# Layer 0's key and value projections: the first value job as a plain product, a second place for raw value weights, row work moved ahead

## Chip, cores and metric

One core of one Trainium2 chip. The metric is the device time of one execution in microseconds; the kernel before took 1749.66 us (median of 3 runs, 1747.58 to 1750.08).

## What is computed

Two gated layers on `x` (8 x 128 x 512) with a context `ctx_4096` (8 x 128 x 512): attention to the context and a feed-forward, twice. All of the change lies in the projections of the context to keys and values and in the norm of `x` that follows them:

```python
x = _rmsnorm(hidden_states, ln_weight)           # hidden_states = _layernorm(x)
h_k = (key_value_states @ w_k.T).reshape(b, lk, H, DH)   # 32 heads of 128
h_v = (key_value_states @ w_v.T).reshape(b, lk, H, DH)
k = (kv @ Wk).reshape(bsz, kv_len, KV_HEADS, HEAD_DIM)   # layer 1, context part
v = (kv @ Wv).reshape(bsz, kv_len, KV_HEADS, HEAD_DIM)
```

## The kernel before

Every fp32 product is made as three matmuls of a high and a low part (`hi*hi`, `hi*lo`, `lo*hi`). ScalarE rounds a raw tile to its high part (`kw_hi`, `vw_hi`, `t_hi`, `ct_hi`), VectorE subtracts that from the raw tile (`low_part`, line 1214: `kw_lo`, `vw_lo`, `t_lo`, `ct_lo`).

The projections are 40 **jobs** of about 10 us. Group `s` = 0 to 7 has four: keys, values, keys, values (k = 0 to 3). Then follow eight context jobs for layer 1, two (k = 4, 5) in each of the stages e = 0 to 3. A job (s, k) multiplies 2 x 2 blocks in Strassen's way with seven products in place of eight, in the order 1, 2, 6, 7, 5, 3, 4 (`product`, line 1908). Products 1 and 2 use blocks as they are (EARLY), 6, 7 and 5 need the sums S2, S3, S1 of weight blocks (MIDDLE) and the differences T2, T3, T1 of context blocks, and 3 and 4 need S4 and A22 (LAST) and T4. A keys product is 6 matmuls 512 wide, a values product 12 matmuls 256 wide. TensorE's order is `products_early` of a job, `products_last` of the job before, `products_middle` of the job. Only job (0, 0) is in plain form, with eight products (`first_products`, line 1929).

A value group has one weight tile: `vraw` is loaded by SyncE (`load_values_weight`, line 376) when VectorE has made all three low parts of the tile before (`vw_lo_done`, 3 counts a tile). The four sums S1, S3, S2, S4 overwrite or extend it: GpSimd makes them (`weight_sums`, line 596) for keys and for the value tiles of groups 0 to 8, VectorE (`value_sums`, line 1344) for the last three context tiles, 9 to 11. Key weights go through `kraw` in the same way. GpSimd takes them in the order values 0, keys 1, values 1, keys 2, and so on; it waits ahead of keys 1 until the low parts of T2, T3 and T1 are there.

Each engine runs an order that is written out by hand, and waits in that order:

- SyncE (line 415): per group, store values of the group before, load keys, store keys, load the next value tile, load keys, store values, store keys. In context stage e: store, load value tile `SG + e + 1`, store.
- ScalarE (line 832): high parts and the first copy of each output quarter from PSUM (`part1`, `part2`, `part4`, `quarter12`). `part4(s, 3)` stands behind `keys_late` and `values_weight(s + 1, EARLY)`.
- VectorE (line 1301): low parts and the second add of each quarter (`quarter11`, `quarter22`, `quarter21`).
- VectorE in the context stages (line 1354): between the adds also the last steps of unpacking the 4-bit codes (`unpack`, in groups 6 and 7), the row statistics of `x` (`row_stats`, line 1179: pairs 0 and 1 in stage 2 behind `quarter22(2, 4)`, pairs 2 and 3 behind `quarter22(2, 5)`) and the normed rows 0 to 2 (`normed_rows`, behind `quarter22(2, 5)` as well, ahead of the statistics). `scaled_rows` on ScalarE multiplies these rows by their root, at the end of stage 2.

The first job of values, (0, 1), waits on TensorE for `part1`, `part2` and `part4` of ScalarE like every other (`products_middle`, line 1969).

Of the kernel before, what the change touches and what calls it, by code (L numbers as in the profile page):

```python
# [58 lines left out]
def build(nc, x, ctx_t, mask, gates, wk0, wv0, wq0, w0, bias0, lnw, qweight, lut4, lut8, ffn0_bias, w1, qk_norm, ffn1_w, ffn1_bias, out):  # L59
    stack = ExitStack()  # L60
    with stack:
# [89 lines left out]
        FIRST_BANK = ((0, 1), (2, 6))  # L151
        EARLY, LATE = slice(A11, A12 + 1), slice(S2, A22 + 1)
# [175 lines left out]
        def nth(product, job):  # L328

            if isinstance(job, int) and job <= 0:  # L330
                return 4 if job == 0 else 0
            if isinstance(job, int) and job == 1 and product < 3:
                return 4 + product
            if isinstance(job, int) and job == LAST_JOB and product in (3, 4):
                return 7 * job + product
            return 7 * job + (-4, -3, 5, 6, 2, 0, 1)[product - 1]
# [30 lines left out]
        def _(sp):  # L367
# [8 lines left out]
            def load_values_weight(s):  # L376

                wait(sp, vw_lo_done, 3 * s)
                sp.dma_start(vraw[:, A22:, :, :], wv0[s, :, :, :, :]).then_inc(vraw_in, 16)
# [35 lines left out]
            def projections(s):  # L415
                first = isinstance(s, int) and s == 0
                last = isinstance(s, int) and s == SG - 1
                if not first:
                    store_values(s - 1, 1)
                load_keys_weight(2 * s + 1)  # L420
                if first:
                    for b in range(B):
                        load_rows(b)
                store_keys(s, 0)
                load_values_weight(s + 1)
                if not last:
                    load_keys_weight(2 * s + 2)
                store_values(s, 0)
                store_keys(s, 1)
# [25 lines left out]
            for e in range(EG):  # L455
                if e == 0:
                    store_values(SG - 1, 1)
                    sp.wait_ge(kw_lo_done, 2 * NG)
                    sp.dma_start(lnw_rows[:, :], lnw.to_broadcast([P, D])).then_inc(lnw_in, 16)
                    load_weight(0, 0)  # L460
                else:
                    store_context(e - 1, 1)
                if e < EG - 1:
                    load_values_weight(SG + e + 1)
                else:
# [103 lines left out]
        def _(pool):  # L569
# [172 lines left out]
        def _(act):  # L742
# [28 lines left out]
            def values_weight(v, part, product):  # L771

                if part == EARLY:
                    act.wait_ge(vraw_in, 16 * (v + 1))
                else:
                    act.wait_ge(vsum_done, 4 * (v + 1))
                wait(act, product_done, nth(product, before(v)))
                nc.scalar.activation(vw_hi[:, part, :, :], vraw[:, part, :, :], ACT.Copy).then_inc(vw_hi_done, 1)
# [43 lines left out]
            values_weight(0, EARLY, 2)  # L822
            difference_hi(T2)
            first_keys(0, 0)
            first_keys(0, 1)
            values_weight(0, MIDDLE, 5)
            difference_hi(T3)
            difference_hi(T1)
            first_keys(1, 0)
            first_keys(1, 1)  # L830

            def projections(s):
# [9 lines left out]
                part1(s, 1)  # L842
                if not first:
                    quarter12(s, 0)
                else:
                    difference_hi(T4)
                    values_weight(0, LAST, 4)
                    act.wait_ge(gate_in, 16)
                    nc.scalar.activation(tg[:, :], tg[:, :], ACT.Tanh).then_inc(tanh_done, 1)
                keys_early(2 * s + 1)  # L850
                part2(s, 1)
                keys_late(2 * s + 1)
                part4(s, 1)
                part1(s, 2)
                quarter12(s, 1)
# [12 lines left out]
            def context_projections(e):  # L868
# [20 lines left out]
                if e == EG - 2:  # L889
                    for b in range(3):  # L890
                        scaled_rows(b)
# [278 lines left out]
        def _(dve):  # L1170
# [53 lines left out]
            def values_weight_lo(v, part):  # L1224
                low_part(vw_lo[:, part, :, :], vraw[:, part, :, :], vw_hi[:, part, :, :], vw_hi_done,
                         3 * v + 1 + (EARLY, MIDDLE, LAST).index(part), vw_lo_done)
# [7 lines left out]
            def quarter11(s, k):  # L1234
                dve.wait_ge(product_done, nth(2, number(s, k)))
                dve.wait_ge(part1_done, number(s, k))
                nc.vector.tensor_tensor(job_out(k, 0, 0), job_out(k, 0, 0), job_bank(k, 1), ALU.add).then_inc(c11_done, 1)

            def quarter22(s, k):
                dve.wait_ge(product_done, nth(7, number(s, k)))  # L1240
                dve.wait_ge(part4_done, number(s, k))
                nc.vector.tensor_tensor(job_out(k, 1, 1), job_out(k, 1, 1), job_bank(k, 2), ALU.add).then_inc(c22_done, 1)

            def quarter21(s, k):
                dve.wait_ge(product_done, nth(4, number(s, k)))
                dve.wait_ge(part2_done, number(s, k))
# [11 lines left out]
            def unpack(plane, steps, packed=qw, scratch=unpacked, index=idx, link=link):  # L1258
# [10 lines left out]
                if "add" in steps:  # L1269
# [4 lines left out]
                      (SG - 1, 0): (2, "shift"), (SG - 1, 1): (2, "mask add"), (SG - 1, 2): (3, "shift"), (SG - 1, 3): (3, "mask add")}  # L1274
# [9 lines left out]
            dve.wait_ge(ctx_in[0], 16)  # L1284
            dve.wait_ge(ctx_in[1], 16)
            difference(T1, craw[:, 1, :, :], craw[:, 0, :, :])
            context_lo(1, 1, 4)
            dve.wait_ge(ctx_in[3], 16)
            dve.wait_ge(diff_done, 1)
            difference(T2, craw[:, 3, :, :], traw[:, T1, :, :])  # L1290
            values_weight_lo(0, EARLY)
            difference(T3, craw[:, 3, :, :], craw[:, 1, :, :])
            difference_lo(T2, 5)
            values_weight_lo(0, MIDDLE)
            difference_lo(T3, 6)
            difference_lo(T1, 7)
            dve.wait_ge(ctx_in[2], 16)
            dve.wait_ge(diff_done, 2)
            difference(T4, craw[:, 2, :, :], traw[:, T2, :, :])

            def projections(s):
# [8 lines left out]
                unpack_part(s, 0)  # L1310
                quarter11(s, 1)
                if not first:
                    quarter21(s, 0)
                else:
                    difference_lo(T4, 8)
                    values_weight_lo(0, LAST)
                keys_early_lo(2 * s + 1)
                keys_late_lo(2 * s + 1)
                quarter22(s, 1)
                unpack_part(s, 1)  # L1320
                quarter11(s, 2)
                quarter21(s, 1)
# [21 lines left out]
            def value_sums(v):  # L1344

                dve.wait_ge(vraw_in, 16 * (v + 1))
                nc.vector.tensor_tensor(vraw[:, S1, :, :], vraw[:, A21, :, :], vraw[:, A22, :, :], ALU.add).then_inc(vsum_done, 1)
                nc.vector.tensor_tensor(vraw[:, S3, :, :], vraw[:, A11, :, :], vraw[:, A21, :, :], ALU.subtract).then_inc(vsum_done, 1)
                dve.wait_ge(vsum_done, 4 * v + 2)
                nc.vector.tensor_tensor(vraw[:, S2, :, :], vraw[:, S1, :, :], vraw[:, A11, :, :], ALU.subtract).then_inc(vsum_done, 1)  # L1350
                dve.wait_ge(vsum_done, 4 * v + 3)
                nc.vector.tensor_tensor(vraw[:, S4, :, :], vraw[:, A12, :, :], vraw[:, S2, :, :], ALU.subtract).then_inc(vsum_done, 1)

            def context_projections(e):
# [5 lines left out]
                if e == 2:  # L1360
                    row_stats(0, 0)
                    row_stats(0, 1)
                if e == EG - 1:
                    transposed_lo(0, 0)
# [11 lines left out]
                if e == EG - 2:  # L1376
                    dve.wait_ge(lnw_in, 16)
                    for b in range(3):
                        normed_rows(0, b)
# [78 lines left out]
            def quarter11_of_queries(n, par):  # L1458
                dve.wait_ge(product_done, of_queries(2, n))
                dve.wait_ge(part1_done, query_job(n))  # L1460
# [3 lines left out]
            def quarter22_of_queries(n, par):  # L1464
                dve.wait_ge(product_done, of_queries(7, n))
                dve.wait_ge(part4_done, query_job(n))
# [3 lines left out]
            def quarter21_of_queries(n, par):  # L1470
                dve.wait_ge(product_done, of_queries(4, n))
                dve.wait_ge(part2_done, query_job(n))
# [399 lines left out]
        def _(pe):  # L1872
# [96 lines left out]
            def products_middle(s, k):  # L1969
                job = number(s, k)  # L1970
                first = isinstance(job, int) and job == 1
# [3 lines left out]
                pe.wait_ge(part1_done, job)  # L1975
# [7 lines left out]
                pe.wait_ge(part2_done, job)  # L1983
                product(5, k, 0, False).then_inc(product_done, 1)

            def products_last(s, k):
                job = number(s, k)
                weight_ready(s, k, 3)
                if isinstance(job, int) and job == 1:
                    pe.wait_ge(t_lo_done, 8)  # L1990
                pe.wait_ge(part4_done, job)
# [4 lines left out]
            def projections(s):  # L1996
                first = isinstance(s, int) and s == 0
                for k in range(1 if first else 0, 4):
# [3 lines left out]
                    elif not (first and k == 1):  # L2002
# [13 lines left out]
            first_products(1)  # L2016
            projections(0)
# [68 lines left out]
            def query_products(n, p):  # L2086
# [12 lines left out]
                if p == 1:  # L2099
# [3 lines left out]
                    pe.wait_ge(part1_done, job)  # L2103
# [3 lines left out]
                if p == 2:  # L2107
                    if first:
                        pe.wait_ge(t_lo_done, 11)
                    pe.wait_ge(part2_done, job)  # L2110
                    query_product(5, 0, False)
                if p == 3:
                    pe.wait_ge(part4_done, job)
# [330 lines left out]
```

## Time and profile before

| | |
|---|---|
| median of 3 runs | 1749.66 us |
| the profiled execution | 1750.18 us, of which the span is 1748.2 us |
| TensorE (PE) busy | 1677.6 us, 96% of the span |
| VectorE (DVE), ScalarE (ACT), GpSimd (POOL) busy | 1219.4, 990.3, 602.3 us |
| chain that ended last, by engine | PE 82%, DVE 9%, ACT 3%, issue 2%, DMA 2%, POOL 1% |
| mean granted clock of TensorE | 0.99 |

The profiled execution's span is the time from its first to its last instruction; 1.98 us lie around it. A row of the timeline gives start and duration in microseconds, engine, line, operation, output <- inputs, and in brackets the idle time ahead and what ended it. TensorE's matmuls overlap in their pipeline, so the distance between starts, not the duration, is what one costs. The clock is given as a share of full speed.

### The profile page before, as it was taken

Reading aid. Unit: us, or ns where it says so; the run is one execution under the profiler, and the core shown is the slowest. Engines: PE = TensorE matmul, PEld = TensorE weight load, DVE = VectorE, ACT = ScalarE, POOL = GpSimd, SP = SyncE. Lnnn points to the kernel's source line nnn. Section 1 sums busy time; section 2 is a strip of 40 time slices with the busy share of each in tenths; the row PEclk is TensorE's granted clock in tenths of the full one; section 3 lists DMA queues with packets and bytes.
Section 4 is the critical chain, followed back from the end, with each engine's and each line's share of the span. In section 5 each row is a group of like instructions: output and inputs, shape, how many; then the busy total and the mean of one; then the engine's idle time right before and its main releaser. Section 6 shows DMA issues by size and latency. Waiting matters only on the chain.

```text
span 1748.2 us, 30756 instructions
## 1 busy us (share of the span) xinstructions
PE 1677.6 (96%) x10179; PEld 1482.1 (85%) x10179; DVE 1219.4 (70%) x2261; ACT 990.3 (57%) x2524; POOL 602.3 (34%) x584
## 2 busy tenths in 40 slices
PE   7999999989899999999997799999999999999998
PEld 6999999988778888888875688888888888888887
DVE  6444447557787777777777876777677777777676
ACT  4344344335766777676664266666666666666663
POOL 4222223201344343433423433333333333333343
PEclk9999999999999999999999999999999999999999
DMA  6444344444223333333322011111111111111001
GB/s 232 154 156 156 144 172 152 172 136 151 88 94 101 107 111 108 110 97 122 97 86 87 26 50 36 49 37 48 36 45 36 37 47 36 48 36 33 19 7 49
DMA packets 80591, 153.31 MB, mean 88 GB/s; under 512 B 6544, under 2 KB 58128, under 8 KB 76944
## 3 DMA queue, kind: packets, MB, share of 16 engines
q1 hardware_dynamic: 80528, 152.50, 25.8%
q8 instruction: 36, 0.59, 0.1%
q14 instruction: 27, 0.22, 0.0%
HBM read 108.43 MB, written 44.04 MB: 87 GB/s over the span
## 4 chain that ended last, share of the span: by engine, by line
PE 82%; DVE 9%; ACT 3%; issue 2%; DMA 2%; POOL 1%; SPq 0%; DVEq 0%; ACTq 0%; POOLq 0%
PE bank L1925 20%; PE bank L1877 15%; PE bank L1879 14%; PE bank L1878 14%; PE bank L2082 7%; PE bank L2293 3%; PE bank L2137 2%; PE bank L2040 2%; PE bank L2319 2%; PE bank L2191 1%; DMA vraw<-wv 1%; PE bank L2028 1%; DVE qw_lo L1216 1%; DVE residual L1434 1%; DVE residual L1436 1%
## 5 line engine op out<-in xcount | busy, mean ns | idle before, releaser
L1877 PE MATMUL bank<-w_hi,xt_hi 128*128 (+2 forms) x512 | 178.0, 348 | 2.7 <-issue 1.2
L710 POOL TENSOR_TENSOR p<-p,rn 128x512 f32<-128x512 f32 x128 | 133.2, 1041 | 121.8 <-DVE rn L1755 118.6
L1879 PE MATMUL bank<-w_hi,xt_lo 128*128 (+2 forms) x512 | 172.6, 337 | 0.0
L1878 PE MATMUL bank<-w_lo,xt_hi 128*128 (+2 forms) x512 | 171.3, 335 | 0.0
L651 POOL TENSOR_TENSOR pr<-pr,rn 128x512 f32<-128x512 f32 x64 | 66.6, 1041 | 301.2 <-DVE rn L1444 301.2
L1098 ACT ACTIVATE p<-bank,nb,q_r 128x256 f32<-128x256 f32 x256 | 141.0, 562 | 6.5 <-DVE nb L1750 4.1
L580 POOL TENSOR_TENSOR q_r<-q_ms,half 128x4 f32<-128x4 f32 x64 | 64.4, 1007 | 191.2 <-DVE q_ms L1730 191.2
L977 ACT ACTIVATE pr<-sc,nmax 128x128 f32<-128x128 f32 x256 | 99.8, 391 | 50.1 <-DVE nmax L1429 50.1
L1877 PE MATMUL bank<-w0o_hi,ot_hi 128*128 128x512 f32 x256 | 107.5, 420 | 17.6 <-DVE residual L1436 17.6
L1925 PE MATMUL bank<-vw_hi,t_hi 128*128 128x256 f32 x384 | 109.9, 286 | 8.1 <-DVE vw_lo L1216 3.3
L1925 PE MATMUL bank<-vw_hi,t_lo 128*128 128x256 f32 x384 | 109.7, 286 | 0.0
L1925 PE MATMUL bank<-vw_lo,t_hi 128*128 128x256 f32 x384 | 109.7, 286 | 0.0
L580 POOL TENSOR_TENSOR k_r<-k_ms,half 128x2 f32<-128x2 f32 x64 | 56.9, 889 | 151.6 <-DVE k_ms L1709 151.6
L1877 PE MATMUL bank<-w_hi,ot_hi 128*128 (+1 forms) x256 | 106.1, 415 | 1.9 <-DVE ot_lo L1771 1.9
L1877 PEld LDWEIGHTS bank<-w_hi,xt_hi 128*128 128x128 f32 x512 | 96.1, 188 | 13.8 <-issue 2.7
L1879 PEld LDWEIGHTS bank<-w_hi,xt_lo 128*128 128x128 f32 x512 | 96.1, 188 | 11.5
L1878 PEld LDWEIGHTS bank<-w_lo,xt_hi 128*128 128x128 f32 x512 | 96.5, 188 | 10.6
L1114 ACT ACTIVATE ot_hi<-bank 128x512 fp32r<-128x512 f32 x64 | 38.3, 598 | 112.3 <-PE bank L1879 112.3
L1879 PE MATMUL bank<-w0o_hi,ot_lo 128*128 128x512 f32 x256 | 101.7, 397 | 0.0
L1878 PE MATMUL bank<-w0o_lo,ot_hi 128*128 128x512 f32 x256 | 101.6, 397 | 0.0
L1879 PE MATMUL bank<-w_hi,ot_lo 128*128 (+1 forms) x256 | 100.4, 392 | 0.0
L1878 PE MATMUL bank<-w_lo,ot_hi 128*128 (+1 forms) x256 | 99.9, 390 | 0.0
(267 smaller groups left out, 5534.1 us busy)
## 6 DMA issues: line engine op xcount, KB each, us to landing
stage<-w SPq DMA_DIRECT2D x35, 512.0 KB, 3.2
keys_of_layer<-kout SPq DMA_DIRECT2D x16, 1024.0 KB, 4.2
values_of_layer<-vout SPq DMA_DIRECT2D x16, 1024.0 KB, 4.8
kt<-keys_of_layer SPq DMA_DIRECT2D x64, 256.0 KB, 3.2
vs<-values_of_layer SPq DMA_DIRECT2D x64, 256.0 KB, 2.8
vraw<-wv SPq DMA_DIRECT2D x12, 1024.0 KB, 6.7
kraw<-wk SPq DMA_DIRECT2D x16, 512.0 KB, 5.2
stage0o<-w SPq DMA_DIRECT2D x16, 512.0 KB, 4.2
```

What stands on the lines that cost most here:

```text
L580: pool.tensor_tensor(dst, src, exponent, ALU.pow).then_inc(done, 1)
L651: pool.tensor_tensor(by4(pr), by4(pr), rn[:, :].unsqueeze(2).to_broadcast([P, 4, P]), ALU.mult).then_inc(norm_done, 1)
L710: pool.tensor_tensor(p1[:, half_p:half_p + 2, :], p1[:, half_p:half_p + 2, :], rn1[:, half_p:half_p + 2].unsqueeze(2).to_broadcast([P, 2, ...
L977: last_op = nc.scalar.activation(by4(pr)[:, a, :], by4(sc)[:, a, :], ACT.Exp, bias=nmax[:, a:a + 1], accum_out=ssum[:, a:a + 1])
L1098: last_op = nc.scalar.activation(p1[:, a, :], by2((S0B, S1B)[a // 2][:, :])[:, a % 2, :], ACT.Exp, bias=nb1[:, a:a + 1], scale=q_r[:, pari ...
L1114: nc.scalar.activation(ot1_hi[:, :], O1B[:, :], ACT.Copy).then_inc(ot1_hi_done, 1)
L1877: nc.tensor.matmul(out_ap, l_hi, r_hi, start=(c == 0), stop=False)
L1878: nc.tensor.matmul(out_ap, l_hi, r_lo, start=False, stop=False)
L1879: op = nc.tensor.matmul(out_ap, l_lo, r_hi, start=False, stop=(c == n - 1))
L1925: op = nc.tensor.matmul(out_ap, l, r, start=start, stop=False, skip_group_check=True)
L2082: op = nc.tensor.matmul(bank[which][:, :], l[:, a, c, :], r[:, c, :], start=start, stop=False, skip_group_check=True)
L2293: op = nc.tensor.transpose(by4((T0B, T1B)[kc][:, :])[:, a, :], p1[:, a, tok(kc)], ident[:, :])
```

## The change

The diff, cut to its core:

```diff
+        with ExitStack() as place:
+            place.enter_context(nc.sbuf_tensor("below_vraw_odd", [P, 4, 2, 512], fp32))
+            vraw_odd = place.enter_context(nc.sbuf_tensor("vraw_odd", [P, 8, 2, 256], fp32))
+        raw_values = lambda v: vraw_odd if isinstance(v, int) and v > SG and (v - SG) % 2 else vraw
             def load_values_weight(s):
+                if isinstance(s, int) and s == SG + 1:
+                    sp.wait_ge(t_lo_done, 8)
+                elif isinstance(s, int) and s > SG + 1:
+                    sp.wait_ge(vw_lo_done, 3 * (s - 1))
+                    sp.wait_ge(vraw_in, 16 * s)
+                else:
+                    wait(sp, vw_lo_done, 3 * s)
# SyncE, group 0: store_values(0, 0) ahead of load_values_weight(1); context stages:
                 if e == 0:
+                    load_values_weight(SG + 1)
                     store_values(SG - 1, 1)
...
-                if e < EG - 1:
-                    load_values_weight(SG + e + 1)
+                if e < EG - 2:
+                    load_values_weight(SG + e + 2)
# GpSimd
-            weight_sums(vraw, vraw_in, vsum_done, 0, 0)
-            pool.wait_ge(t_lo_done, 7)
+            pool.wait_ge(t_lo_done, 8)
                 weight_sums(kraw, kraw_in, ksum_done, 2 * s + 1, 2 * s)
+                if isinstance(s, int) and s == 0:
+                    weight_sums(vraw, vraw_in, vsum_done, 0, 0)
                 weight_sums(vraw, vraw_in, vsum_done, s + 1, s + 1)
# ScalarE, start: high parts of A22, A11, A12 and of A21 of value tile 0, then
...
+            first_values(0, 0)
+            difference_hi(T4)
...
+            keys_early(1)
+            first_values(0, 1)
+            first_values(1, 0)
+            keys_late(1)
+            first_values(1, 1)
# ScalarE, group 0
+                part1(s, 2)
...
+                    act.wait_ge(vsum_done, 4)
+                    act.wait_ge(product_done, 8)
+                    nc.scalar.activation(vw_hi[:, S2:S4 + 1, :, :], vraw[:, S2:S4 + 1, :, :], ACT.Copy).then_inc(vw_hi_done, 1)
                 part2(s, 2)
# ScalarE, context stages
                 part4(e, 4)
+                if e == EG - 2:
+                    for b in range(3):
+                        scaled_rows(b)
# VectorE, start: the two low parts of tile 0, then T1, T2, T3, lo(T2), lo(T3), T4, lo(T1), lo(T4)
# VectorE, group 0: the third low part of tile 0 (S2 to S4) between quarter11(0, 2) and quarter22(0, 2)
# VectorE, context stages
                 quarter22(e, 4)
-                if e == 2:
+                if e == 0:
+                    unpack(3, "mask add")
+                if e == 1:
                     row_stats(0, 0)
                     row_stats(0, 1)
+                if e == EG - 2:
+                    dve.wait_ge(lnw_in, 16)
+                    for b in range(3):
+                        normed_rows(0, b)
...
                 quarter22(e, 5)
-                if e == EG - 2:
-                    dve.wait_ge(lnw_in, 16)
-                    for b in range(3):
-                        normed_rows(0, b)
+                if e == 1:
                     row_stats(0, 2)
                     row_stats(0, 3)
# TensorE
+            def first_values():
+                pe.wait_ge(vw_lo_done, 2)
+                for n in range(2):
+                    for u in range(2):
+                        start = True
+                        for k in range(2):
+                            x_hi, x_lo = quarter(ct_hi, k, n), quarter(ct_lo, k, n)
+                            for m, a in ((0, (A11, A12)[k]), (1, (FIRST_A21, A22)[k])):
+                                for c in range(2):
+                                    for l, r in ((x_hi, vw_hi), (x_hi, vw_lo), (x_lo, vw_hi)):
+                                        op = nc.tensor.matmul(by2(bank[FIRST_VALUES_BANK[n][u]][:, :])[:, m, :], l[:, c, tok(u)],
+                                                              r[:, a, c, :], start=start, stop=False, skip_group_check=True)
+                                        start = False
+                        op.then_inc(product_done, 1)
             def weight_ready(s, k, part):
-                    pe.wait_ge(vw_lo_done, 3 * group_of(s, k) + part)
+                    pe.wait_ge(vw_lo_done, 3 if isinstance(s, int) and (s, k) == (0, 3) else 3 * group_of(s, k) + part)
```

Job (0, 1) is `first_values` now, in its own four banks; job (0, 2) is the first in Strassen's form, and waits for the T differences. The counts of `product_done` and `part1_done` to `part4_done` shift by what the plain job leaves out. `vraw_odd` holds tiles 9 and 11; it lies in the place of the low part of the transposed rows, so VectorE waits for the last value low part before it writes there.

## Rows read from the trace of the kernel before

**Rows 1.** Timeline of TensorE: its waits in the context stages.
```profile
335.97 0.39 PE L1925 MATMUL bank<-vw_hi,t_hi 128*128 128x256 f32 x1 [0.77 <-DVE vw_lo L1216]
354.82 0.58 PE L1925 MATMUL bank<-vw_hi,ct_hi 128*128 128x256 f32 x1 [4.44 <-DVE vw_lo L1216]
377.08 0.39 PE L1925 MATMUL bank<-vw_hi,ct_hi 128*128 128x256 f32 x1 [0.26 <-DVE vw_lo L1216]
397.57 0.39 PE L1925 MATMUL bank<-vw_hi,ct_hi 128*128 128x256 f32 x1 [0.40 <-DVE vw_lo L1216]
406.06 0.39 PE L1925 MATMUL bank<-vw_hi,t_hi 128*128 128x256 f32 x1 [2.56 <-DVE vw_lo L1216]
```

**Rows 2.** Chain that ended last, 300 to 450 us: start, length, what.
```profile
339.45 11.42 DMA vraw<-wv
354.82 17.69 PE bank L1925 x132
377.08 20.11 PE bank L1925 x168
406.06 6.06 PE bank L1925 x36
```

**Rows 3.** Windows of TensorE: stretch, its length, busy time (instructions), granted clock, DMA share, GB/s.
```profile
354.00:356.00 2.00, 1.18 (x5) 0.50 0.00 0
408.00:410.00 2.00, 2.00 (x11) 0.50 0.73 243
```

**Rows 4.** Timeline of VectorE in the context stages.
```profile
398.51 2.07 DVE L1206 SCALAR_TENSOR_TENSOR z<-residual,mv,lnw_rows 128x512 f32<-128x512 f32 x3
400.50 1.27 DVE L1185 BATCH_NORM_STATS2 stats<-residual 128x6 f32<-128x512 f32 x2
...
404.25 1.75 DVE L1216 TENSOR_TENSOR vw_lo<-vraw,vw_hi 128x1536 fp32r<-128x1536 f32 x1
```

**Rows 5.** Timeline of TensorE at the start.
```profile
19.98 0.28 PE L1925 MATMUL bank<-vw_hi,ct_hi 128*128 128x256 f32 x1
...
25.89 0.36 PE L1925 MATMUL bank<-vw_hi,t_hi 128*128 128x256 f32 x1 [2.92 <-ACT vout L795]
...
30.87 0.36 PE L1925 MATMUL bank<-vw_hi,t_hi 128*128 128x256 f32 x1 [1.89 <-ACT vout L799]
...
43.63 0.28 PE L1925 MATMUL bank<-vw_hi,ct_hi 128*128 128x256 f32 x1
...
56.36 0.28 PE L1925 MATMUL bank<-vw_hi,ct_hi 128*128 128x256 f32 x1
```

**Rows 6.** Timeline of ScalarE at the start.
```profile
12.27 1.06 ACT L778 ACTIVATE vw_hi<-vraw 128x1024 fp32r<-128x1024 f32 x1 [1.44 <-DMA vraw<-wv]
...
20.91 1.49 ACT L778 ACTIVATE vw_hi<-vraw 128x1536 fp32r<-128x1536 f32 x1 [3.59 <-POOL vraw L604]
...
51.37 1.26 ACT L769 ACTIVATE kw_hi<-kraw 128x1280 fp32r<-128x1280 f32 x1
53.76 0.60 ACT L803 ACTIVATE vout<-bank 128x512 f32<-128x512 f32 x1 [0.18 <-PE bank L1925]
```

**Rows 7.** Timeline of VectorE at the start.
```profile
22.43 1.76 DVE L1216 TENSOR_TENSOR vw_lo<-vraw,vw_hi 128x1536 fp32r<-128x1536 f32 x1 [0.47 <-ACT vw_hi L778]
...
26.38 1.22 DVE L1277 TENSOR_TENSOR traw<-craw,traw 128x1024 f32<-128x1024 f32 x1
```

**Rows 8.** Timeline of GpSimd at the start.
```profile
18.71 2.16 POOL L604 TENSOR_TENSOR vraw<-vraw 128x512 f32<-128x512 f32 x1
26.54 1.66 POOL L599 TENSOR_TENSOR kraw<-kraw 128x256 f32<-128x256 f32 x1 [5.67 <-DVE t_lo L1216]
...
36.51 1.30 POOL L599 TENSOR_TENSOR vraw<-vraw 128x512 f32<-128x512 f32 x1 [4.27 <-DMA vraw<-wv]
...
41.76 0.74 POOL L599 TENSOR_TENSOR kraw<-kraw 128x256 f32<-128x256 f32 x1
```

**Rows 9.** DMA issues from 30 to 50 us: KB each, us to landing.
```profile
vraw<-wv SPq DMA_DIRECT2D x1, 1024.0 KB, 4.8
```

More of the change, by code:

```diff
@@ L331, in nth @@
                 return 4 if job == 0 else 0
-            if isinstance(job, int) and job == 1 and product < 3:
-                return 4 + product
+            if isinstance(job, int) and job == 2 and product < 3:
+                return 8 + product
             if isinstance(job, int) and job == LAST_JOB and product in (3, 4):
-                return 7 * job + product
-            return 7 * job + (-4, -3, 5, 6, 2, 0, 1)[product - 1]
+                return 7 * job + product - 3
+            return 7 * job + (-7, -6, 2, 3, -1, -3, -2)[product - 1]
+        nth_part = lambda job: job - 1
+        raw_values = lambda v: vraw_odd if isinstance(v, int) and v > SG and (v - SG) % 2 else vraw
         def number(s, k):
@@ L424, in projections @@
                 store_keys(s, 0)
+                if first:
+                    store_values(0, 0)
                 load_values_weight(s + 1)
@@ L427, in projections @@
                     load_keys_weight(2 * s + 2)
-                store_values(s, 0)
+                if not first:
+                    store_values(s, 0)
                 store_keys(s, 1)
@@ L841, in projections @@
                     part4(s, 0)
-                part1(s, 1)
+                    part1(s, 1)
+                    quarter12(s, 0)
+                    keys_early(2 * s + 1)
+                    part2(s, 1)
+                    keys_late(2 * s + 1)
+                    part4(s, 1)
+                part1(s, 2)
                 if not first:
-                    quarter12(s, 0)
+                    quarter12(s, 1)
                 else:
[L846 to L855, printed above, removed]
+                    act.wait_ge(vsum_done, 4)
+                    act.wait_ge(product_done, 8)
+                    nc.scalar.activation(vw_hi[:, S2:S4 + 1, :, :], vraw[:, S2:S4 + 1, :, :], ACT.Copy).then_inc(vw_hi_done, 1)
                 part2(s, 2)
@@ L1309, in projections @@
                     values_weight_lo(s, LAST)
-                unpack_part(s, 0)
-                quarter11(s, 1)
-                if not first:
+                    unpack_part(s, 0)
+                    quarter11(s, 1)
                     quarter21(s, 0)
-                else:
-                    difference_lo(T4, 8)
-                    values_weight_lo(0, LAST)
                 keys_early_lo(2 * s + 1)
                 keys_late_lo(2 * s + 1)
-                quarter22(s, 1)
-                unpack_part(s, 1)
+                if not first:
+                    quarter22(s, 1)
+                    unpack_part(s, 1)
                 quarter11(s, 2)
-                quarter21(s, 1)
+                if not first:
+                    quarter21(s, 1)
+                else:
+                    low_part(vw_lo[:, S2:S4 + 1, :, :], vraw[:, S2:S4 + 1, :, :], vw_hi[:, S2:S4 + 1, :, :], vw_hi_done, 3, vw_lo_done)
                 quarter22(s, 2)
@@ L1970, in products_middle @@
                 job = number(s, k)
-                first = isinstance(job, int) and job == 1
+                first = isinstance(job, int) and job == 2
                 weight_ready(s, k, 2)
@@ L1974, in products_middle @@
                     pe.wait_ge(t_lo_done, 5)
-                pe.wait_ge(part1_done, job)
+                pe.wait_ge(part1_done, nth_part(job))
                 product(6, k, 0, False).then_inc(product_done, 1)
@@ L1982, in products_middle @@
                     pe.wait_ge(t_lo_done, 7)
-                pe.wait_ge(part2_done, job)
+                pe.wait_ge(part2_done, nth_part(job))
                 product(5, k, 0, False).then_inc(product_done, 1)
@@ L1988, in products_last @@
                 weight_ready(s, k, 3)
-                if isinstance(job, int) and job == 1:
+                if isinstance(job, int) and job == 2:
                     pe.wait_ge(t_lo_done, 8)
-                pe.wait_ge(part4_done, job)
+                pe.wait_ge(part4_done, nth_part(job))
                 product(3, k, 0, False).then_inc(product_done, 1)
@@ L1997, in projections @@
                 first = isinstance(s, int) and s == 0
-                for k in range(1 if first else 0, 4):
+                for k in range(2 if first else 0, 4):
                     products_early(s, k)
@@ L2001, in projections @@
                         products_last(s - 1, 3)
-                    elif not (first and k == 1):
+                    elif not (first and k == 2):
                         products_last(s, k - 1)
@@ L2102, in query_products @@
                         pe.wait_ge(t_lo_done, 10)
-                    pe.wait_ge(part1_done, job)
+                    pe.wait_ge(part1_done, nth_part(job))
                     query_product(6, 0, False)
@@ L2109, in query_products @@
                         pe.wait_ge(t_lo_done, 11)
[L2110 removed]
+                    pe.wait_ge(part2_done, nth_part(job))
                     query_product(5, 0, False)
                 if p == 3:
[L2113 removed]
+                    pe.wait_ge(part4_done, nth_part(job))
                     query_product(3, 0, False)
```

70 lines of the change are left out of this document (38 added, 32 removed).

## The prediction, made before the change was run

> **What bounds the kernel now.** TensorE is busy for 96% of the span, so a change that leaves its work alone can only win what its waits and its half-clock stretches cost. I read its waits first, then its timeline around them, the chain for what stands behind them, and the windows for the clock. Of the waits, two places are touched. In the context stages it waits five times for a low part of value weights: 0.77, 4.44, 0.26, 0.40 and 2.56 us, 8.43 in all [rows 1]. The reader should see that the two long ones differ: the 4.44 begins the first product of stage 1, and the chain has a load of 11.42 us behind it, issued only when the tile before was used up [rows 2]; the 2.56 begins the middle products of stage 3, and VectorE was then at normed rows and statistics [rows 4]. At the start, TensorE waits 2.92 and 1.89 us in job (0, 1) for ScalarE's copies [rows 5].
>
> **The clock adds to long waits.** After 4.44 and 2.56 us the granted clock is 0.50, the 1.2 GHz level of two [rows 3]. A steady stretch has 168 matmuls in 20.11 us, 0.1197 each. The 132 after the 4.44 took 17.69 where that gives 15.80: 1.89 lost; the 36 after the 2.56 took 6.06 in place of 4.31: 1.75 lost [rows 2]. The context stages so lose 8.43 + 1.89 + 1.75 = 12.07 us.
>
> **Context stages, after.** Load 9 leaves at the stages' beginning, into a tile that is free, ahead of the values' store, which is due some ten us later; its issue costs SyncE about a microsecond in which nothing behind it is ready. Its cover is the slack of that stage: without it, the megabyte would share the queue with the last keys' store and delay `part1(0, 4)`, which TensorE needs only 36 narrow matmuls, 4.3 us, after the product it copies. Loads 10 and 11 wait for the third low part of tiles 8 and 9, as the loads before them did, with context stores queued behind that are due later. So the 4.44 and its clock go; next late is VectorE's own row of sums and low part, as between the other stages, where 0.26 and 0.40 are left [rows 1]: I take 0.35 for each of the three.
>
> The last unpacking step leaves its place ahead of the middle low part of tile 8, so the 0.77 goes. It lands behind `quarter22(0, 4)`, where statistics stood in stage 2 with only 0.40 behind them. The normed rows 0 to 2 (1.99 us from 398.51 to 400.50) and two pairs of statistics (3.75 us up to 404.25) stood together ahead of a middle low part [rows 4]; now the statistics alone stand there, one stage earlier. 2.56 - 1.99 = 0.57 should be left of that wait, say 0.6, in stage 2. ScalarE's three scaled rows now stand ahead of `part1(2, 5)`, about two us later than before, where TensorE again leaves it 4.3 us; GpSimd's roots run in its idle time. Left over: 3 x 0.35 + 0.6 = 1.65, all too short for the clock (0.77 left no mark). **Gain: 12.07 - 1.65 = 10.4 us.** Bounds: nothing below the short waits, and the whole 2.56 + 1.75 again in stage 2.
>
> **The start, after.** The plain job has 96 matmuls for 84, 12 x 0.1197 = 1.4 us more, and needs no T and no ScalarE copy in between. From 19.98 [rows 5] it runs to 31.5, if its weights are there: the tile lands at 12.27, ScalarE makes four of its blocks in about 2.1 us (1.49 for 1536 wide), and VectorE follows with 1.76 and, by the same slope, 0.7 [rows 6, 7]: 16.2, in time. Three adds of VectorE and four copies of ScalarE go, four copies come, off the path. Job (0, 2) could then have its early and first middle products done by 37.1 and job (0, 3) could begin at 38.5, where it began at 43.63 [rows 5].
>
> But the sums of tile 0 have become late. GpSimd now waits for all eight low parts of the context. VectorE begins at 13.8 with 1.76 + 0.7 and eight operations of 1.22 [rows 7]: 26.0, and about half a us of waits for ScalarE makes 26.5. Then come four sums of keys (0.74 each, 3.0) and four of values (36.51 to 41.76, 5.25) [rows 8]. Beside VectorE's low parts such sums took 1.66 and 2.16 in place of 0.74 and 1.30, so 0.92 and 0.86 more [rows 8]; one of each kind meets one. 26.5 + 3.0 + 0.92 + 5.25 + 0.86 = 36.5. ScalarE's third high part is 2048 wide: 1.06 and 1.49 for 1024 and 1536 make 1.92 [rows 6]; VectorE's low part likewise 2.30 from 1.22 and 1.76 [rows 7]. So the third low part is done at T = 40.8, ten us after the before. Two things hang on it: `part2(0, 2)` stands behind the high part on ScalarE and holds product 5 from 37.1 to 39.1, and `weight_ready` holds all of job (0, 3) until T. So far 43.63 - 40.8 = 2.8 us are won.
>
> They are given back. Load 1 waits for T on SyncE, with the load of keys 2 queued behind it, and GpSimd takes values 1 before keys 2. From T: load 4.8 [rows 9], sums 5.25 + 0.86, sums of keys 2 3.0 [rows 8], and on ScalarE `keys_late` 1.26, the early high part of tile 1 1.06, and only then `part4(0, 3)` 0.60 [rows 6]: T + 16.8 = 57.6. Up to there TensorE has job (0, 3) early (24 matmuls at 0.1197, 2.8; keys products, half as many of twice the width, take as long), job (0, 2) last (2.8), job (0, 3) middle (4.3) and the next job's early products (2.8): T + 12.7. It waits some 4 us for `part4(0, 3)`, and product 3 starts at 57.6, where it did at 56.36 [rows 5]: 1.2 late, and a wait of that length has cost 1.75 of clock [rows 2]. **Loss: 1.2 + 1.75 = 3.0 us.** From there group 1 goes on as before, its loads gated by TensorE's own progress.
>
> The prices of the meetings on GpSimd are the softest. The Trainium skill ("SBUF — State Buffer", section "SBUF: two separate sides") says that a VectorE operation with two SBUF inputs and a GpSimd operation that reads SBUF lock one port pair, and that the later one blocks until the other ends. By it each meeting would cost up to the whole VectorE operation, about 0.7, 1.5 and 0.7 in place of my 0.92, 0.86 and 0.86, and the loss would be 3.3.
>
> Bounds without that: no meeting at all gives T = 39.0 and product 3 at 54.9, 1.4 early, with the clock's 1.75 or without; two meetings for each counted one add 2.6.
>
> **Sum.** 10.4 - 3.0 = 7.4 us less than the profiled execution's 1750.18: 1742.8. The median of the runs is 0.5 below that execution, so 1749.66 - 7.4 = 1742.3.
>
> **Rivals.**
> - *The start costs nothing.* No meetings, so product 3 starts 1.4 early; with the clock's 1.75 the start is 0.3 slower, without it 1.4 faster. For it: GpSimd's sums at 36.51 ran at 1.30 beside VectorE's adds from PSUM. Against it: the two low parts of keys 1 fall within its sums. Time 1739.5 to 1737.9, middle 1738.7. Chance 0.20.
> - *Statistics only move the wait.* If VectorE's middle low part of tile 10 is as late in stage 2 as it was in stage 3, 2.56 + 1.75 stand for my 0.6: 3.7 more, 1746.0. Against it: the normed rows are taken from there. Chance 0.12.
> - *The second tile does not do what it is for.* If VectorE's sums, not the load, hold stage 1, 4.44 + 1.89 stay for my 0.35: 6.0 more, 1748.3. Against it: the load stands right ahead of those sums in the chain [rows 2]. Chance 0.05.
> - *Slower: GpSimd's sums at the start.* If all 16 between 26.5 and `part4(0, 3)` take the price beside VectorE, 8 x 0.92 + 8 x 0.86 = 14.2, less the 2.6 counted, is 11.6 more on the one chain: 1753.9. It decides when product 3 of job (0, 3) starts after 65.0 (56.36 + 10.4 - 1.75). For it: every step of that chain is in series. Against it: VectorE has few low parts then. By the skill's rule above only a running VectorE operation of that kind can hold GpSimd, which leaves no room for sixteen meetings. Chance 0.04.
>
> **How the numbers follow.** The forecast has 0.59. This kernel's runs can tell about 0.2%, 3.5 us, from no change, so faster means below 1746.2: the forecast but for 0.03, the first rival, half of the second, 0.82. Slower is the last rival and a little of the rest, 0.05; the same has 0.13. The range goes from the first rival's end, 1738.0, to 1747.0, which takes in two meetings for one (1744.9) and the second rival; it leaves out the last two rivals and the edges.
>
> **What would show it.** In the changed profile: no wait on a load in the context stages, three of 0.2 to 0.5 us ahead of stages 1 to 3, one near 0.6 ahead of stage 2's middle products, clock 1.00 throughout; no idle TensorE from 20 to about 37 us; a wait of some 2 us for `part2(0, 2)`; the first job of group 1's early products followed by a wait of about 4 us for `part4(0, 3)`, with half clock behind it. A wait there under 1 us, or a third low part before 38 us, makes the start too dear in my sum; a wait above 2 us anywhere in the context stages makes the gain too big.

## The result, and the profile after

The changed kernel took 1741.75 us (median of 7 runs, 1741.42 to 1743.98) beside 1749.42 us for the kernel before (7 runs): a ratio of 0.9961, 95% interval 0.9950 to 0.9972. The forecast was 1742.3 in a range of 1738.0 to 1747.0. The profiled execution's span is 1739.9 us, 8.3 less than before. A few executions (one of the kernel before, one each of experiments 5 and 8) were far slower than the others of the same kernel, by 100 us and more, and the ratios leave them out.

The context stages first: TensorE's timeline of the changed kernel, its waits in stages 0 to 3.

```profile
351.66 0.38 PE L1963 MATMUL bank<-vw_hi,ct_hi 128*128 128x256 f32 x1 [0.25 <-DVE vw_lo L1250]
...
372.00 0.39 PE L1963 MATMUL bank<-vw_hi,ct_hi 128*128 128x256 f32 x1 [0.40 <-DVE vw_lo L1250]
378.51 0.39 PE L1963 MATMUL bank<-vw_hi,t_hi 128*128 128x256 f32 x1 [0.57 <-DVE vw_lo L1250]
393.18 0.39 PE L1963 MATMUL bank<-vw_hi,ct_hi 128*128 128x256 f32 x1 [0.26 <-DVE vw_lo L1250]
```

The five waits of [rows 1], 8.43 us, have become four, 1.48 us in all: none ahead of stage 0's middle products, 0.25 to 0.40 ahead of stages 1 to 3, and 0.57 in stage 2, behind the two pairs of statistics. The load that now leaves at the place of the long one of [rows 2] still takes 11.2 us, but TensorE does not wait for what stands behind it. A window at the same time as [rows 3] shows the clock at full:

```profile
354.00:356.00 2.00, 2.00 (x20) 1.00 0.00 0
```

At the start TensorE's timeline reads as follows.

```profile
19.43 0.28 PE L2003 MATMUL bank<-vw_hi,ct_hi 128*128 128x256 f32 x1
...
30.74 0.40 PE L1963 MATMUL bank<-ct_hi,kw_hi 128*128 128x512 f32 x1
...
38.83 0.47 PE L1963 MATMUL bank<-t_hi,kw_hi 128*128 128x512 f32 x1 [2.00 <-ACT kout L817]
...
40.58 0.39 PE L1963 MATMUL bank<-vw_hi,ct_hi 128*128 128x256 f32 x1
...
50.60 0.40 PE L1963 MATMUL bank<-ct_hi,kw_hi 128*128 128x512 f32 x1
...
56.81 0.39 PE L1963 MATMUL bank<-vw_hi,ct_hi 128*128 128x256 f32 x1 [3.23 <-ACT vout L821]
...
61.27 0.40 PE L1963 MATMUL bank<-t_hi,kw_hi 128*128 128x512 f32 x1
```

The plain job runs from 19.43 to 30.74 without a wait. Job (0, 3) begins at 40.58, where [rows 5] had 43.63. Then product 3 of that job starts at 56.81, 0.45 later than the 56.36 of [rows 5], after 3.23 us of waiting for `part4(0, 3)`; and the 4.46 us from there to 61.27 hold the 24 narrow matmuls that take 2.85 at full clock. The window says why:

```profile
58.00:60.00 2.00, 2.00 (x11) 0.50 0.00 0
```

What the 3.23 us waited for stands in the chain that ended last, in order of time: start, length, what.

```profile
36.29 1.92 ACT vw_hi L889
38.24 2.30 DVE vw_lo L1250
40.55 4.78 DMA vraw<-wv
...
45.41 1.28 POOL vraw L616
...
53.30 0.73 POOL kraw L621
...
55.23 1.04 ACT vw_hi L796
56.27 0.49 ACT vout L821
56.81 13.20 PE bank L1963 x73
```

The third low part ends at 40.54; the load, eight sums on GpSimd and three operations on ScalarE follow it in series, and TensorE is last. Two pairs of rows of TensorE then part the gain into start and context stages. The first row of each fence is the first product of job (1, 1) with a T difference, the second one the second attention score; the upper fence is the kernel before, the lower one the changed kernel.

```profile
68.92 0.28 PE L1925 MATMUL bank<-vw_hi,t_hi 128*128 128x256 f32 x1
...
436.31 1.16 PE L2137 MATMUL bank<-kt,queries_of_layer 128*128 128x128 f32 x8 [0.69 <-ACT queries_of_layer L912]
```
```profile
70.99 0.28 PE L1963 MATMUL bank<-vw_hi,t_hi 128*128 128x256 f32 x1
...
427.61 1.16 PE L2192 MATMUL bank<-kt,queries_of_layer 128*128 128x128 f32 x8 [0.69 <-ACT queries_of_layer L946]
```

Up to group 1 the change has lost 70.99 - 68.92 = 2.07 us. By the attention it is 8.70 ahead, so the context stages won 10.77 (no wait of TensorE lies between group 1 and these stages, in either kernel). Behind that, 0.4 of the 8.70 is lost again up to the end of the span, in stages that the change does not touch.

### The profile page after: what moved, and what is told of

Read it like the earlier page. It is cut to its first block, busy times and chain, and to the rows that moved or that the text cites. A ratio compares the mean times of both kernels' runs of the same rounds, so it can differ in the third digit from the quotient of the medians.

```text
span 1739.9 us, 30799 instructions
## 1 busy us (share of the span) xinstructions
PE 1673.4 (96%) x10191; PEld 1477.8 (85%) x10191; DVE 1216.2 (70%) x2258; ACT 990.4 (57%) x2524; POOL 599.1 (34%) x584
## 4 chain that ended last, share of the span: by engine, by line
PE 81%; DVE 10%; ACT 4%; issue 2%; DMA 1%; POOL 1%; SPq 0%; DVEq 0%; ACTq 0%; POOLq 0%
PE bank L1963 20%; PE bank L1915 14%; PE bank L1917 14%; PE bank L1916 14%; PE bank L2137 6%; PE bank L2348 3%; PE bank L2192 2%; PE bank L2095 2%; PE bank L2374 2%; PE bank L2246 1%; PE bank L2083 1%; DVE qw_lo L1250 1%; DVE nmax L1467 1%; DVE sc L1465 1%; DMA vraw<-wv 1%
## 5 line engine op out<-in xcount | busy, mean ns | idle before, releaser
L1963 PE MATMUL bank<-vw_hi,t_hi 128*128 128x256 f32 x368 | 104.5, 284 | 0.6 <-DVE vw_lo L1250 0.6
L1963 PE MATMUL bank<-vw_lo,t_hi 128*128 128x256 f32 x368 | 104.5, 284 | 0.0
L1963 PE MATMUL bank<-vw_hi,t_lo 128*128 128x256 f32 x368 | 104.5, 284 | 0.0
```

The lines of the kernel that those rows point to most:

```text
L1963: op = nc.tensor.matmul(out_ap, l, r, start=start, stop=False, skip_group_check=True)
```

## The experiments

Every ratio is to the kernel before; the changed kernel itself has 0.9961. The attention's score of the rows above is called "the score".

**1. The old start with the new context stages.** The kernel before, with only the second tile, the moved rows and the moved unpacking step.

```diff
-            first_values()
-            projections(0)       # from job (0, 2)
+            projections(0)       # from job (0, 1), with seven products
```

> The start of the kernel before (job (0, 1) in seven products, the sums of value tile 0 first) with the changed context stages. Theory (the context stages win 10.4 to 10.8 us, the new start loses about 2): the span falls from 1748.2 to about 1737.6, some 2 below the changed kernel's 1739.9; the profile shows the 2.92 and 1.89 us waits at the start and four waits of 0.25 to 0.6 in the context stages, with the clock at 1.00 there. Rival (the new start wins its two waits of 4.8 us, and the context stages win only some 5): the span is about 1743, slower than the changed kernel.

Measured: ratio 0.9936 (0.9922 to 0.9951), span 1737.1. The waits at the start are back (3.35 and 0.65, and 0.30 for a low part), the first T product of job (1, 1) starts at 68.23, 2.76 ahead of the changed kernel, and the score at 425.30, 2.31 ahead. So the context stages alone give more than the whole change, and the new start is a loss. The rival falls. Between the two rows the kernel before takes 367.39 us and this one 357.07: 10.32 less, where the changed kernel has 10.77 less. The old start varies too (68.92 in the kernel before, 68.23 here), so the loss of the new one is 2.1 to 2.8 us.

**2. The new start alone.**

```diff
-        raw_values = lambda v: vraw_odd if isinstance(v, int) and v > SG and (v - SG) % 2 else vraw
+        raw_values = lambda v: vraw
```

(and loads, rows and unpacking in their old places)

> The new start alone, with the context stages of before. Theory: the first copies of group 1 come about 2 us later than in the kernel before, and the span rises from 1748.2 to about 1750.3; the five waits of the context stages are back (0.77, 4.44, 0.26, 0.40, 2.56). Rival (the plain job pays for itself): span under 1747.

Measured: ratio 1.0016 (1.0007 to 1.0025), span 1749.9: slower than the kernel before, by 0.16%. The first T product of job (1, 1) is at 71.25, 2.3 late. In the context stages five waits are back, the longest 3.80 here. The start differs from that of the changed kernel in one place, as TensorE's timeline shows:

```profile
39.15 0.47 PE L1952 MATMUL bank<-t_hi,kw_hi 128*128 128x512 f32 x1 [2.02 <-ACT kout L810]
...
57.07 0.39 PE L1952 MATMUL bank<-vw_hi,ct_hi 128*128 128x256 f32 x1 [1.84 <-ACT vout L814]
```

After the 2.02 us the granted clock was 0.62 and 0.52 from 40 to 44 us, where the changed kernel had 1.00 after 2.00. TensorE came to product 3 later by that, and waited 1.84 in place of 3.23; product 3 started only 0.26 later (and value tile 0 had landed 0.32 later, see the last section). Time lost ahead of a chain that is late anyway is not lost twice.

**3. One raw tile again.** The changed kernel with the loads of tiles 9 to 11 behind the tile used up.

```diff
-                if e < EG - 2:
-                    load_values_weight(SG + e + 2)
+                if e < EG - 1:
+                    load_values_weight(SG + e + 1)
```

(and tiles 9 and 11 go into `vraw` again)

> The changed kernel with all raw value weights in one tile again, loaded where the kernel before loads them; row work and unpacking stay moved. Theory (the load behind the used tile holds stage 1): TensorE waits 3.8 to 4.4 us at the beginning of stage 1 with half clock after it, the short waits elsewhere stay at 0.25 to 0.6; the span rises from 1739.9 by 5.5 to 6.1, to about 1745.6. Rival (VectorE's sums and low part would be that late in any case): less than 1 us more.

Measured: ratio 0.9984 (0.9975 to 0.9993), span 1748.1. TensorE's row:

```profile
356.75 0.58 PE L1956 MATMUL bank<-vw_hi,ct_hi 128*128 128x256 f32 x1 [3.94 <-DVE vw_lo L1243]
```

The score comes 6.56 later than in the changed kernel, of which 1.41 were there in group 1 already (69.61 for 68.20, the first keys of job (1, 1)): 5.15 in the context stages, 3.69 of it the wait (3.94 for 0.25). The rest, 1.46, goes with the half clock behind it (0.56 and 0.58 from 356 to 360 us). The rival falls; the load was the cause. The span is 8.2 longer, not the 5.5 to 6.1 expected: 1.41 came at the start, and 1.6 behind the score, in stages where the kernels are the same. This execution was the slowest of ten (1749.86); the median, 1747.09, is 5.3 above the changed kernel's.

**4. The rows in their old places.**

```diff
-                if e == 1:
+                if e == 2:
                     row_stats(0, 0)
                     row_stats(0, 1)
```

(normed rows and the other statistics behind `quarter22(2, 5)`, scaled rows behind `part4(2, 5)`)

> The changed kernel with row statistics, normed rows and scaled rows in their old places, in stage 2. Theory (3.75 us of statistics and 1.99 of normed rows together ahead of a middle low part make the 2.56 us wait): that wait is back ahead of stage 3's middle products with half clock after it, and the 0.57 in stage 2 goes: 2.0 + 1.75 more, span about 1743.6. Rival (the wait came with the late stage 1 and VectorE has room without it): less than 1 us more.

Measured: ratio 0.9976 (0.9967 to 0.9985), span 1744.5. TensorE's row:

```profile
402.43 0.39 PE L1962 MATMUL bank<-vw_hi,t_hi 128*128 128x256 f32 x1 [2.56 <-DVE vw_lo L1250]
```

The 2.56 is back to the hundredth. The score is 4.96 late, 1.24 of it from the start: 3.72 in the context stages for the expected 3.75. The waits there are 3.47 in place of 1.48, 1.99 more; the rest, 1.73, goes with the half clock (0.50 from 404 to 406 us).

**5. The unpacking step in its old place.**

```diff
-                if e == 0:
-                    unpack(3, "mask add")
+                      (SG - 1, 3): (3, "mask add")}   # in UNPACK
```

> The changed kernel with the last unpacking step in its old place, at the end of group 7. Theory (that step alone makes the 0.77 us wait ahead of stage 0's middle products, and costs nothing behind quarter22(0, 4)): the wait of 0.77 is back with the clock at 1.00, the wait ahead of stage 1 stays at 0.25, the span is about 0.8 higher than the changed kernel's, less than what the times can tell. Rival (its new place makes part of the 0.25 ahead of stage 1): that wait goes, and the sum is within 0.5.

Measured: the wait of 0.79 is back, the one ahead of stage 1 is 0.26 as before, the clock is 1.00. The time does not decide: ratio 0.9970 (0.9959 to 0.9981), runs from 1740.93 to 1745.78. In the profiled execution (span 1744.0) the score is 2.35 late, 1.07 of it from the start and 0.79 from this wait. The other 0.5 lies in the projections, and its cause is open; what is left of the 4.1, 1.75, comes behind the score, where the two kernels are the same.

**6. Keys 2 ahead of values 1**, on SyncE and on GpSimd, in group 0.

```diff
+                if first:
+                    load_keys_weight(2)
                 load_values_weight(s + 1)
-                if not last:
+                if not last and not first:
                     load_keys_weight(2 * s + 2)
```

(and the sums in the same order)

> The changed kernel, but in group 0 the load and the sums of keys 2 stand ahead of those of values 1. Theory (the wait of 3.23 us for part4(0, 3) and its half-clock 1.61 come from GpSimd's series of sums behind the late third low part): both go, about 4.8 us, span about 1735.1. Rival (the load of values 1 or its middle part is as late and takes the wait over): TensorE waits 2 us or more within group 1, and the span is 1737.5 or more.

Measured: ratio 0.9932 (0.9918 to 0.9946), span 1736.0. The wait for `part4(0, 3)` is gone, and nothing in group 1 takes its place: the cause is the series behind the third low part. The score is 3.05 ahead of the changed kernel, not 4.8. Two things took the rest. The first keys job took longer here, so that the plain job began at 20.56 in place of 19.43, and the copies, T differences and sums that follow the keys job came 0.70 later (GpSimd's first sum 27.22 for 26.52, product 5 39.55 for 38.83). And the wait for `part2(0, 2)`, 1.97 here, had half clock behind it in this execution, which made the way from there to job (0, 3) 0.94 longer:

```profile
40.00:42.00 2.00, 2.00 (x6) 0.50 0.00 0
```

**7. The same, and job (0, 3) let in earlier.**

```diff
-                    pe.wait_ge(vw_lo_done, 3 if isinstance(s, int) and (s, k) == (0, 3) else ...)
+                    pe.wait_ge(vw_lo_done, (2, 3, 3)[part - 1] if isinstance(s, int) and (s, k) == (0, 3) else ...)
                 else:
+                    part2(s, 2)
                     act.wait_ge(vsum_done, 4)
```

(and `part2(0, 2)` no longer behind the third high part)

> As keys_first, and besides part2(0, 2) stands ahead of the third high part on ScalarE, and the early products of job (0, 3) wait for the second count of value low parts only. Theory (the 2.0 us wait ahead of product 5 is the place of part2 in ScalarE's order, and the early products need nothing of the third part): 2.0 less than keys_first, span about 1733.1. Rival (the third low part holds the middle products of job (0, 3) instead): no more than 0.5 less than keys_first, with a wait for vw_lo ahead of those products.

Measured: 1735.22 us, ratio 0.9919 (0.9905 to 0.9933), span 1733.3: the lowest median of all, ahead of both kernels. The 2.0 us wait is gone. TensorE waits twice for about one us, at full clock:

```profile
34.67 0.50 PE L1969 MATMUL bank<-t_hi,kw_hi 128*128 128x512 f32 x1 [0.94 <-DVE kw_lo L1256]
...
55.94 0.47 PE L1969 MATMUL bank<-t_hi,kw_hi 128*128 128x512 f32 x1 [1.05 <-ACT kout L817]
...
65.73 0.28 PE L1969 MATMUL bank<-vw_hi,t_hi 128*128 128x256 f32 x1
```

The first T product of job (1, 1) is at 65.73, 3.2 ahead of the kernel before and 2.5 ahead of the old start in experiment 1: with this order the plain job does pay. What each of its two edits gives alone is open.

**8. GpSimd's sums without their wait**, run twice; the profile read here is the second.

```diff
-            pool.wait_ge(t_lo_done, 8)
```

> The changed kernel without GpSimd's wait for the eight context low parts: its sums of keys 1 and values 0 begin when keys 1 land, about 16.4, beside VectorE's differences and low parts. Theory (the sums' start sets the late third low part): the third low part moves from 40.5 to about 37, the wait of 2.0 for part2 goes, the wait of 3.2 for part4(0, 3) shrinks to about 2; span 1735 to 1737. Rival (VectorE and GpSimd hold each other up): VectorE's eight operations double from 1.22 to about 2.3, TensorE waits 1 to 3 us for the low part of T2 or T3 in job (0, 2), and the span is no lower than 1739.

> The same kernel as no_sum_wait, for a profile with the clock undisturbed. Theory of GpSimd's late sums: third low part at 37 to 38, a wait of 1 to 2 us for part4(0, 3). Theory of the two engines holding each other up: all eight of GpSimd's sums take 1.6 and 2.2 us, VectorE's differences and low parts 1.7 to 2.3, and TensorE waits about 1 us for a low part of keys 1 in job (0, 2).

Measured: ratio 0.9946 (0.9927 to 0.9965); in the second profile a span of 1738.3. GpSimd begins 7.5 us earlier, at 19.02, when keys 1 land (expected at 16.4), but seven of its eight operations take 1.6 to 2.3 us in place of 0.74 and 1.30, and VectorE's beside them 1.7 to 2.3 in place of 1.22. Its first three sums of values 0:

```profile
25.01 2.28 POOL L616 TENSOR_TENSOR vraw<-vraw 128x512 f32<-128x512 f32 x1
27.25 2.27 POOL L617 TENSOR_TENSOR vraw<-vraw 128x512 f32<-128x512 f32 x1
29.61 2.16 POOL L619 TENSOR_TENSOR vraw<-vraw 128x512 f32<-128x512 f32 x1
```

The third low part ends at 38.8, 1.7 earlier, and the 2.0 us wait goes; the one for `part4(0, 3)` is still 2.77, at 55.04, with half clock. Each theory has half: the sums' start does set the third low part, and the two engines hold each other up, with a wait of 0.55 us for TensorE. The sizes missed: the third low part was expected at 37 to 38, the wait at 1 to 2 us. Value tile 0 landed 0.8 later here (13.12 for 12.33); counted from that landing, the third low part is 2.5 earlier.

**9. Both: as 7, without GpSimd's wait.**

> keys_first_gate without GpSimd's wait for the eight context low parts. Theory: its two waits of 0.94 and 1.05 us at the start (low part of keys 1; copy of job (1, 0) behind the middle high part of values 1) both go back to late sums, and both go: span about 1731.3 for keys_first_gate's 1733.3. Rival (VectorE and GpSimd hold each other up): a new wait of 1 to 3 us in job (0, 2), span 1733.3 or more.

Measured: ratio 0.9932 (0.9916 to 0.9948), span 1735.0, no better than 7. The waits are 1.11, 0.19 and 1.05. The late low part of keys 1 now stands behind VectorE's own slowed operations. The other wait still hangs on GpSimd's sums of values 1 (the last two take 2.42 and 2.14 for 1.29, beside VectorE's low parts), whose load leaves when the third low part ends; that end is at 42.65 here, 1.2 later than in 7, although the sums of tile 0 were done at 32.3: ScalarE's third high part, now behind `part2(0, 2)`, begins 0.7 later, and VectorE's low part behind it takes 2.81 for 2.29. So GpSimd's wait makes neither of the two, and taking it away gives nothing here.

## Why the prediction came out as it did

**Context stages: 10.4 forecast, 10.77 measured.** The mechanisms are those of the forecast, each shown by undoing it: the load behind the used tile (experiment 3, 5.15), statistics and normed rows together (experiment 4, 3.72), the unpacking step (experiment 5, 0.79). The waits left over were put at 1.65 and measured 1.48. What [rows 1] lost was read off as wait plus clock, and for the two long waits both came back when the cause did. Of the 10.77, 6.95 are waits; the other 3.82 were put at 3.64 of clock. That no wait on a load is left, and that the clock is full, is as it was foretold.

**Start: a loss of 3.0 forecast, 2.07 measured; this term was mis-sized.** Its mechanism held: the third low part was put at 40.8 and ended at 40.54; the wait for `part2(0, 2)` was put at 37.1 to 39.1 and lasted from 36.83 to 38.83; the wait behind it was put on `part4(0, 3)`, some 4 us, and was there with 3.23. Product 3 was put at 57.6 and started at 56.81. 0.26 of that is the third low part, the rest the chain from there to product 3: 16.8 forecast, 56.81 - 40.54 = 16.3 measured. The meeting of GpSimd's sums of values 1 with VectorE cost 0.33, not 0.86, as GpSimd's rows show (1.62 beside 1.30); and ScalarE's three operations, counted end to end, overlap a little. The clock took 1.61 for 1.75. The first rival, a start at no cost, did not come true. One operation in each of the three groups of four sums met a low part, as forecast, but the prices were not those of the rows: 0.31 for keys 1 (1.05 for 0.74) in place of 0.92, 1.11 for values 0 (2.41 for 1.30) in place of 0.86, and 0.33 for values 1, together 1.75 for 2.64.

Two things here were luck. The forecast gave the 2.0 us wait no clock and no reason for that; it had none, but had in experiments 2 and 6. And value tile 0 landed at 12.33, as in the kernel before (12.27), while in experiments 3 to 5 it landed 1.05 to 1.31 later and product 3 with it.

GpSimd's and VectorE's rows of the one long meeting show how the price is made:

```profile
31.12 1.29 POOL L617 TENSOR_TENSOR vraw<-vraw 128x512 f32<-128x512 f32 x1
32.48 2.41 POOL L619 TENSOR_TENSOR vraw<-vraw 128x512 f32<-128x512 f32 x1
```
```profile
31.24 2.52 DVE L1250 TENSOR_TENSOR kw_lo<-kraw,kw_hi 128x1280 fp32r<-128x1280 f32 x1 [4.27 <-ACT kw_hi L787]
```

VectorE's low part began at 31.24, while GpSimd's sum ran to 32.41, and ended at 33.76, some 1.35 behind that, for the 1.49 that it takes alone. GpSimd's next sum began at 32.48 and ended at 34.89, 1.13 after VectorE's. GpSimd's first sum took its usual 1.29 although VectorE's operation had begun in it. So they went one after the other, and did not share. The Trainium skill ("SBUF — State Buffer", section "SBUF: two separate sides") says that such a pair takes turns with one port pair and that the later one blocks; the trace agrees here, with 2.52 and 2.41. A meeting then costs what is left of the other's operation, anything from nothing to all of it, and a price read from one row is one draw from that span: the three draws here were 0.31, 1.11 and 0.33.

**The sum.** 7.4 forecast; 7.67 between the medians, 8.3 between the two profiled spans. The loss at the start was smaller by 0.9 and the gain larger by 0.4, and about 0.4 went in the later stages, where experiment 5, the same there, lost 1.75. The forecast of 1742.3 and the 1741.75 measured so lie nearer to each other than their terms do, which is in part luck.

**The rivals.** The rows did not move their wait (0.57, not 2.56), the second tile does what it is for (experiment 3), and the slower case had no room: product 3 would have had to start after 65.0 and started at 56.81.

## What to carry to other kernels

A wait that is removed at the front can only be cashed if what the same edit makes late is not on the next chain: here the sums of one weight tile, put last in a queue, held the next load, the next sums and a copy of another job, and the plain job that saved 4.8 us of waits cost 2.07 in place of winning them. Ask of an edit which operation is now last, and what stands in line behind it on every queue. Where two tiles share a queue, serve first the one that the critical engine's next order stands behind: turning two loads and their sums around, moving one copy ahead and opening one wait to what it needs were together worth 0.4% here, as much as the whole change.

## What was not expected of the hardware

In the projections, the same wait of 2.0 us had half clock behind it in two profiles (0.50 and 0.52 in windows from 40 to 44 us, experiments 6 and 2) and full clock in the changed kernel and experiments 3 to 5. The 1.89 at the start of the kernel before had it too (0.50 from 32 to 34 us), and the 1.84 of experiment 2 (0.50 from 58 to 60); the 2.92 of the kernel before had 1.00 right behind it (26 to 30 us). The waits of about one us in experiments 7 and 9 had none. What decides is open.

The first keys job takes more or less long with the same instructions. Two timelines of TensorE, of the changed kernel and of experiment 3:

```profile
6.88 2.05 PE L1977 MATMUL bank<-ct_hi,kw_hi 128*128 128x512 f32 x4 [6.88 <-ACT ct_hi L800]
8.72 1.54 PE L1983 MATMUL bank<-ct_hi,kw_lo 128*128 128x512 f32 x4
10.10 1.10 PE L1987 MATMUL bank<-ct_lo,kw_hi 128*128 128x512 f32 x4
11.03 1.09 PE L1977 MATMUL bank<-ct_hi,kw_hi 128*128 128x512 f32 x4
```
```profile
6.92 2.04 PE L1970 MATMUL bank<-ct_hi,kw_hi 128*128 128x512 f32 x4 [6.92 <-ACT ct_hi L793]
8.77 1.91 PE L1976 MATMUL bank<-ct_hi,kw_lo 128*128 128x512 f32 x4
10.47 1.57 PE L1980 MATMUL bank<-ct_lo,kw_hi 128*128 128x512 f32 x4
11.88 1.10 PE L1970 MATMUL bank<-ct_hi,kw_hi 128*128 128x512 f32 x4
```

Four matmuls take 1.84 us at first and 0.93 later, and the turn from one to the other comes about 0.85 us earlier in the first kernel. The plain job so starts between 19.4 and 20.6. In experiment 6 the chain to TensorE's next wait runs through this job and moves with it. In the changed kernel and experiments 2 to 5 it does not: there the chain that ends at product 3 begins with the landing of value tile 0. ScalarE's first rows behind that landing, of the changed kernel and of experiment 3:

```profile
12.33 1.49 ACT L841 ACTIVATE vw_hi<-vraw 128x1536 fp32r<-128x1536 f32 x1 [1.42 <-DMA vraw<-wv]
```
```profile
13.64 1.49 ACT L834 ACTIVATE vw_hi<-vraw 128x1536 fp32r<-128x1536 f32 x1 [1.92 <-DMA vraw<-wv]
```

The two are 1.31 apart, and so are the starts of product 3, 56.81 and 58.12. In experiments 2, 4 and 5 the rows stand at 12.65, 13.48 and 13.38, product 3 at 57.07, 57.88 and 57.85. So the start's part of the differences in experiments 3 to 5 (1.41, 1.24 and 1.07) comes from when one load landed, and is not the doing of their edits. Why that landing varies is open.
